# Loading gate and up weights by halves, with block 1's x between them

### What is the reference?

```python
xn = layernorm(x)
s = tanh(xn @ W1.T + b1) @ w2.T + b2              # one score for each token
e = exp(s - max(s))
ctx = cumsum(e * xn) / cumsum(e)                  # along the sequence
attn = tanh(concat(ctx, xn) @ Wc.T + bc)
ffn = (silu(xn @ wg.T) * (xn @ wu.T)) @ wd.T      # hidden 768, weights / 127
out = x + attn + ffn
```

### What does the change do?

Gate and up weights are each loaded in two halves of the hidden units with a semaphore of their own, block 1's x comes behind the first gate half, and w2's row ahead of the bias row and the down weights. The planner's landing times follow, the second up half is due later, and `Sv` is not planned before 17.5 us.

```diff
-SENT = {"W1h": 5.6, "Wgh": 8.9, "Wuh": 12.5,
+SENT = {"W1h": 5.6, ("Wgh", 0): 8.8, ("Wgh", 1): 11.1, ("Wuh", 0): 12.1, ("Wuh", 1): 13.2, "Sv": 17.5,
         "Wdh": 22.0, "K1": 36.0, "Kc": 38.0, "Wch": 50.0}
-X_SENT = (0.0, 10.4, 20.0)
+X_SENT = (0.0, 10.4, 19.0)
...
-    due["Wgh", 0, 1], due["Wuh", 0, 1] = -3.9, -1.9
+    due["Wgh", 0, 1], due["Wuh", 0, 1] = -3.9, 3.0
...
-        t = X_SENT[st[1]] if st[0] == "B" and st[1] < FIRST_X else SENT.get(st[0], 0.0)
+        t = X_SENT[st[1]] if st[0] == "B" and st[1] < FIRST_X else SENT.get(st[0], SENT.get(st[::2], 0.0))
...
             elif kind == "Wgh":
-                pool.wait_ge(s_wg, 16)
+                pool.wait_ge(s_wg[k], 16)
...
             elif kind == "Wuh":
-                pool.wait_ge(s_wu, 16)
+                pool.wait_ge(s_wu[k], 16)
...
+        def load_half(sp, dst, w, n, done):
+            columns_of = slice(n * HID // 2, (n + 1) * HID // 2)
+            sp.dma_start(of_hidden(dst.bitcast(I32), n), rows_of(w)[:, :, columns_of]).then_inc(done[n], 16)
...
-            sp.dma_start(half(wg32.bitcast(I32)), rows_of(wg)).then_inc(s_wg, 16)
+            load_half(sp, wg32, wg, 0, s_wg)
             load_x(sp, 1)
-            sp.dma_start(half(wu32.bitcast(I32)), rows_of(wu)).then_inc(s_wu, 16)
+            load_half(sp, wg32, wg, 1, s_wg)
+            load_half(sp, wu32, wu, 0, s_wu)
+            load_half(sp, wu32, wu, 1, s_wu)
+            sp.dma_start(w2b, w2b2_in[0:D].partition_broadcast(P)).then_inc(s_w2, 16)
             sp.dma_start(b1_every, biases[0:D].partition_broadcast(P)).then_inc(s_b1, 16)
             sp.dma_start(wd32.bitcast(I32).rearrange("p (k n) -> p k n", k=KH), rows_of(wd)).then_inc(s_wd, 16)
             load_x(sp, 2)
-            sp.dma_start(w2b, w2b2_in[0:D].partition_broadcast(P)).then_inc(s_w2, 16)
```

More of the change, by code:

```diff
@@ L571, in block_kernel @@
         s_x = [sem(f"s_x{i}") for i in range(NBLK)]
-        s_w1, s_wc, s_wg, s_wu, s_wd, s_tri = map(sem, ("s_w1", "s_wc", "s_wg", "s_wu", "s_wd", "s_tri"))
+        s_w1, s_wc, s_wd, s_tri = map(sem, ("s_w1", "s_wc", "s_wd", "s_tri"))
+        s_wg, s_wu = [sem("s_wg0"), sem("s_wg1")], [sem("s_wu0"), sem("s_wu1")]
         s_b, s_b1, s_w2, s_bc, s_b2, s_ident, s_out, s_er, s_again = map(sem, ("s_b", "s_b1", "s_w2", "s_bc", "s_b2", "s_ident", "s_out", "s_er", "s_again"))
```

### What does the profiler show before the change?

The page is one execution under the profiler, slowest core; times in us unless marked ns, Lnnn a source line. Parts: engine busy times, 40 slices in busy tenths (PEclk is TensorE's granted clock), DMA queues, the critical chain, the costliest instruction groups (busy, mean ns, idle before and its releaser), DMA issues.

```text
span 395.1 us, 7867 instructions
## 1 busy us (share of the span) xinstructions
PE 386.6 (98%) x2735; PEld 268.6 (68%) x2735; DVE 290.5 (74%) x604; ACT 234.2 (59%) x436; POOL 213.6 (54%) x301
## 2 busy tenths in 40 slices
PE   8979999999999999999999999999999999999996
PEld 3446567766657686777777776767677676676765
DVE  6699999978698879584959976678576765754351
ACT  4456676768994656896546576264453644536250
POOL 0726788875724999694826404856356555502000
PEclk9989999999999999999999999999999999999999
DMA  8960545656734143337410104132322340100001
GB/s 256 324 219 19 105 108 110 146 157 94 189 68 136 32 95 92 95 86 130 108 40 32 50 28 144 47 112 88 70 60 57 98 83 27 53 28 27 28 27 61
DMA packets 55231, 36.82 MB, mean 93 GB/s; under 512 B 31889, under 2 KB 50578, under 8 KB 55186
## 3 DMA queue, kind: packets, MB, share of 16 engines
q1 hardware_dynamic: 54896, 35.99, 35.3%
q10 hardware_dynamic: 290, 0.26, 0.2%
HBM read 20.45 MB, written 8.45 MB: 73 GB/s over the span
## 4 chain that ended last, share of the span: by engine, by line
PE 94%; DMA 2%; DVE 1%; issue 1%; SPq 1%; ACT 0%; POOL 0%; POOLq 0%; DVEq 0%
PE bank L782 43%; PE bank L814 40%; PE bank L834 9%; DMA xres<-in_x 2%; DVE stats L1041 0%; DVE minus_half L1103 0%; SPq L1372 0%; DVE newton L1106 0%; DVE rows L1194 0%; PE bank L746 0%; DVE bank L1209 0%; ACT bank L920 0%; POOL xnat L1335 0%; SPq L1439 0%; PE bank L889 0%
## 5 line engine op out<-in xcount | busy, mean ns | idle before, releaser
L814 PE MATMUL bank<-xt,narrow 128*128 128x512 f16 x768 | 178.4, 379 | 0.1
L814 PEld LDWEIGHTS bank<-xt,narrow 128*128 128x128 f16 x768 | 75.3, 98 | 75.0 <-issue 0.6
L782 PE MATMUL bank<-narrow,wide 128*128 128x256 f16 x792 | 96.4, 273 | 0.0
L782 PE MATMUL bank<-narrow,xt 128*128 128x256 f16 x744 | 91.5, 275 | 2.6 <-ACT bank L920 2.6
L1209 DVE SCALAR_TENSOR_TENSOR bank<-bank,sg 128x512 f32<-128x512 f32 x96 | 66.2, 696 | 29.9 <-PE bank L814 23.7
L782 PEld LDWEIGHTS bank<-narrow,xt 128*128 128x128 f16 x744 | 73.3, 99 | 21.8 <-ACT bank L920 3.1
L975 ACT ACTIVATE sg<-bank 128x512 f32<-128x512 f32 x96 | 56.9, 596 | 52.6 <-PE bank L814 51.1
L1354 POOL TENSOR_TENSOR wide<-ex,wide 128x512 f16<-128x512 f32 x32 | 39.3, 1244 | 84.1 <-ACT wide L996 84.1
L782 PEld LDWEIGHTS bank<-narrow,wide 128*128 128x128 f16 x792 | 77.5, 98 | 9.4
L982 ACT ACTIVATE wide<-bank 128x512 f16<-128x512 f32 x90 | 53.2, 594 | 43.7 <-DVE bank L1209 37.5
L1214 DVE TENSOR_TENSOR wide<-bank,wide 128x512 f16<-128x512 f32 x90 | 60.3, 678 | 12.0 <-ACT wide L982 11.0
(11 more groups left out here) (111 smaller groups left out, 266.5 us busy)
## 6 DMA issues: line engine op xcount, KB each, us to landing
rows<-scratch SPq DMA_DIRECT2D x16, 512.0 KB, 5.2
out_y<-xres SPq DMA_DIRECT2D x31, 256.0 KB, 2.1
xres<-in_x SPq DMA_DIRECT2D x15, 512.0 KB, 5.1
xt<-xt SPq DMA_TRANSPOSE x56, 2.5
wide<-in_wg SPq DMA_DIRECT2D x1, 768.0 KB, 7.1
wide<-in_wu SPq DMA_DIRECT2D x1, 768.0 KB, 9.4
wide<-in_wd SPq DMA_DIRECT2D x1, 768.0 KB, 10.6
wide<-in_wc SPq DMA_DIRECT2D x1, 512.0 KB, 8.3
```

The costliest lines, as they stand in the source:

```text
L782: return pe.matmul(dst, lhs, rhs, start=False, stop=stop, skip_group_check=True)
L814: mm = pe.matmul(b[:, :], pg.up(which, k, j), pg.xn(sx, k, tok), start=n == 0, stop=n == len(todo) - 1)
```

### What were the times without the change?

| | |
|---|---|
| time, median of 3 (lowest, highest) | 395.23 us (394.2, 396.96) |
| profiled execution, its span | 397.23 us, 395.1 us |
| TensorE busy | 386.6 us (98%) |
| VectorE, ScalarE, GpSimd busy | 290.5, 234.2, 213.6 us |
| chain that ended last | TensorE 94%, DMA 2%, VectorE 1% |
| gate weights landed, converted (both halves) | 9.85, 11.49 us |
| up weights landed, converted | 13.13, 14.76 us |
| block 1's x landed | 11.13 us |
| DMA from 12 to 24 us | 335 to 358 GB/s |

### What was expected?

TensorE, busy 98% of the span, was taken as the bound, so only its fill loss could be won: 2.65 + 1.68 = 4.33 us, about 3.2 expected; 395.2 - 3.2 = 392.0 us, range 390.5 to 395.0.

### What happened to the run time?

New time over old: 0.9918, so faster.

The changed kernel takes 392.37 us (median of 10 runs, 391.86 to 394.06); the kernel before, beside it, 395.99 us (10 runs, 394.2 to 397.68). The ratio is 0.9918, 95% interval 0.9897 to 0.994: faster by 0.8%. The profiled execution took 392.16 us, its span 390.0 us.

The account below looks back on a forecast made before the run.

Parts of the forecast that it names:

- TensorE loses time once in the fill: Before block 1's score sums TensorE waits 2.65 us for ScalarE's bank seed; with 1.68 us afterwards, hardly more than 4.33 us available.
- The price of the clock: After TensorE's stop, granted clock 0.50 from 22 to 24 us makes matmuls slower: 1.43 + 0.25 = 1.68 us.
- x of block 1 and the weights by halves help by being sooner: In the fill, half the gate weights following block 1's x brings x, root, table load and first silu some 1.1 us sooner.
- I expect a rest of the stop: Score sums still cost VectorE 2.7 us in the fill, so only about 3.2 of 4.33 us is won.
- the sum of 3.2 us: Total gain expected from TensorE's stop in the fill and the low clock behind it: about 3.2 of 4.33 us.
- The way to a slower end: Second up half behind block 1's normalisation on GpSimd; TensorE stops 2.65 us, products shift some 1.5 us, 396.7 us; slower 0.06.

### Why was the prediction right in size, and where a step of it missed?

The main cause: while the pipeline filled, VectorE's list had block 0's score sums ahead of the first product of gate and up, and the sums waited for w2's row, which had been requested behind the bias row, the down weights and x of block 2 (128, 768 and 512 KB). VectorE stood still for 2.34 us and then did the sums until 20.35 us; product, seed of the score bank (ScalarE writes the bias into it) and TensorE followed one after the other, and TensorE stopped for 2.65 us ahead of block 1's score matmuls. After the change, at 392.37 us for 395.99 (ratio 0.9918), the product is at 15.03 us and there is no stop. Either cure alone removes it: with only the sums planned later the kernel took 393.66 us (0.9933, 0.9908 to 0.9957), with only w2's row requested sooner 393.39 us (0.9946, 0.992 to 0.9972). The gate and up halves alone leave it: 394.44 us (0.9967, 0.9946 to 0.9988), with a stop of 2.68 us in the profile.

Point by point:

- That TensorE loses time once in the fill, in this stop, for the causes just named, and that hardly more than 4.33 us were to be had (2.65 for the stop, 1.68 for the low clock behind it): right in the causes, a little short in the sum. The profiled fill became 5.01 us shorter, 4.33 of them the stop and the clock; the other 0.68 are TensorE's earlier first gate sum and block 1's transposes.
- The price of the clock: right for the profiled execution. Behind the stop the granted clock was 0.50, the lower of its two levels (1.2 in place of 2.4 GHz), and 24 matmuls took 1.68 us more. The Trainium skill, "TensorE: Matmul & The Clock Gate", Part 1, says that "the default state is throttled, and activity releases the throttle"; the profiles agree, 0.50 behind stops of 2.65 and 2.68 us and 1.00 from 22 to 24 us in the kernels without such a stop. But the prediction counted this price as if every execution paid it. In 31 of the 48 executions of the kernel before that ran beside the experiments the mean granted clock was 0.998 or more, against 0.994 in the profiled one, so there at most a part of it was paid.
- That x of block 1 and the weights by halves help by being sooner: in the changed kernel x's statistics started 1.46 us sooner (forecast 1.1) and silu 1.47, but this was not what won most. In the kernel with the halves alone the time went into a longer wait for w2's row, 4.19 us for 2.34. In the whole change the profile gives the earlier loads the 0.68 us above; the medians, 0.9918 with the halves and 0.9933 with the later sums alone, do not tell the two apart.
- "I expect a rest of the stop": this step failed. It subtracted 1.1 us from 4.33 because the sums must still cost VectorE 2.7 us in the fill. The planner put them at 29.72 us, after the fill, where TensorE did not wait for them; the rest was nil. Nor is 2.7 us what the sums always take: one of the four took 1.68 us beside a conversion on GpSimd, and in the kernel with the halves alone all four took 1.39 us.
- That the sum of 3.2 us came near the median gain of 3.62 was luck in part, as a second error went the other way: 4.33 us were read from one dear execution. The profiled execution of before took 397.23 us, the median was 395.99. Part of this is the clock, as said. Part is that a TensorE that reaches the stop later loses less in it: with 3.71 us of delay ahead the old kernel's score matmuls started at 22.30 us in place of 22.22, and its span was 393.2 us in place of 395.1, though its VectorE was sooner too, with the product at 19.21 us. The changed kernel passes such delays on: 1.36 us more ahead became 1.26 us at its end. So, as far as these profiles show, the change wins more where TensorE starts early than where it starts late. That the spread of the changed kernel's ten executions (six at 389.7 to 390.3 us, four at 391.4 to 391.9) comes from such starts is argued, not shown for each: its profile has the first gate sum at 10.50 us and a span of 390.0, those of the later sums alone and of the whole change with the sums early have 12.38 and 12.35 and spans of 392.1 and 392.0.
- The way to a slower end, that GpSimd would convert up's second half behind block 1's normalisation and TensorE stop for it, did not come about: the half was converted from 12.43 to 13.26 us, the normalisation began at 13.84.

### What carries over to other kernels?

A step whose result is not wanted for long but that stands early in an in-order list holds up everything behind it: look, in the fill, for an engine that idles on a small late load and ask what stands behind that in its list; either the load goes ahead or the step goes back, and here one of the two was enough. A gain read from one profile is the gain of that execution: look first where it lies among the others, and whether the stop that is to go has been hiding delays ahead of it, which the new kernel will show at its end.

### What was not expected of the hardware?

TensorE's first matmuls do not always run at the same speed. In four profiles the four idle matmuls of 512 columns took 1.04 us (the kernel before, the changed one, the halves alone, w2's row sooner alone), in those of the later sums alone and of the whole change with the sums early 1.89 us. There the matmuls next to them ran long too, and the first gate sum was 1.88 and 1.85 us later than in the changed kernel; the granted-clock column reads 1.00 in all of them over this stretch, so only the durations show it. They are nearly twice as long, as the score matmuls were at a granted clock of 0.50 (2.74 us for 1.31). The Trainium skill, "TensorE: Matmul & The Clock Gate", Part 1, calls the number of cold matmuls at the start, those at the lower level, "run-variable"; the durations agree.

VectorE's score sums and GpSimd's work beside them lengthen each other: one sum took 1.68 us beside a conversion in the profile of before, where others take 0.42, and GpSimd's normalisation of block 1 took 3.09, 3.11 and 3.14 us with sums beside it in three kernels, 2.17 and 2.18 without. The Trainium skill, "GPSIMD Engine Reference", 1. Specifications, lists GpSimd's SBUF interfaces as shared with VectorE, with contention for VectorE instructions in a 2-port mode or with two SBUF inputs; the sums read two, and the traces agree, with 1.68 us for 0.42 and 3.09 for 2.18.
